# Two cross attentions as unrolled, row-tiled pipelines in a two-layer decoder kernel

## What was changed

The cross attentions lose their hardware loop and the class that did the LayerNorm, and become one unrolled list of iterations over batches, in which five batches stand at different steps. Scores for the softmax run in row tiles of 32 rows (two heads of 16 rows, the other masked to zero in the keys), scores for the maxima in row tiles of 64 rows (four heads). Context, masks and selectors are loaded once; inputs and outputs are read and written in the resident tiles without DMA. Banks 0 to 3 hold the scores, banks 4 and 5 the scores for the maxima, and all other steps take banks 6 and 7 in turn. In the mixing stage the logits are computed in four column tiles of 32, copied, and turned by TensorE.

```diff
+        q = sb("q", [P, QD, KC, SEQ], PD)
+        k = sb("k", [P, QD, KC, HU, CTX], PD)
+        v = sb("v", [P, VD, H, WIDE])
         neg_max = sb("neg_max", [P, TB, H])
         rest = sb("rest", [P, TB, H])
         max_parts = sb("max_parts", [P, TB, P // H, H], BF16)
-        max_t = sb("max_t", [P, SEQ], BF16)
-        probs = sb("probs", [P, H, SEQ])
-        raw = sb("raw", [P, UNITS, SEQ])
+        max_t = sb("max_t", [P, 2, SEQ], BF16)
+        probs = sb("probs", [P, 2, H, SEQ])
+        raw = sb("raw", [P, 2, 2, SEQ])
...
+        def units(i):
+            u = [("pv", 2 * (i - 1) + x) for x in range(2)] if valid(i - 1) else []
+            u += [("q", i + 2), ("kv", i + 2)] if valid(i + 2) else []
+            u += [("tq", 2 * (i - 1) + t) for t in range(TB)] if valid(i - 1) else []
+            u += [("x", i - 2)] if valid(i - 2) else []
+            u += [("ot", i - 1)] if valid(i - 1) else []
+            u += [("mt", i + 1)] if valid(i + 1) else []
+            return u + ([("out", i - 1)] if valid(i - 1) else [])
+
+        ITERATIONS = range(-2, B + 2)
+        order = [unit for i in ITERATIONS for unit in units(i)]
+        bank_of = {unit: 6 + n % 2 for n, unit in enumerate(order)}
+        previous = {unit: order[n - 2] if n >= 2 else None for n, unit in enumerate(order)}
...
+                def prepare(b):
+                    if half:
+                        if b >= 2:
+                            pool.wait_ge(q_done, b - 1)
+                        nc.gpsimd.tensor_copy(xt16[:, b % 2, :, :], core.xt_of(b)).then_inc(x_cast, 1)
+                    else:
+                        nc.gpsimd.tensor_tensor(core.x_of(b), core.x_of(b),
+                                                bo[:, :].unsqueeze(1).to_broadcast([P, TB, D]), ALU.add)\
+                            .then_inc(bias_added, 1)
...
+                def exponentials(b, c):
+                    if b >= 2:
+                        act.wait_ge(pv_done, 2 * (b - 1))
+                    for r in range(4):
+                        act.wait_ge(s_done, 8 * b + 4 * c + r + 1)
+                        h = HC * c + 2 * r
+                        nc.scalar.activation(probs[0:CTX, b % 2, h:h + 2, :],
+                                             PS[0:CTX, r, :].rearrange("p (h n) -> p h n", n=SEQ), ACT.Exp)\
+                            .then_inc(exp_ready, 1)
...
+                    k_from = k_round[:] if half else k_bank(b)
+                    for c in range(KC):
+                        nc.vector.scalar_tensor_tensor(k[:, b % QD, c, :, :],
+                                                       k_from[:, c, :].unsqueeze(1).to_broadcast([P, HU, CTX]),
+                                                       bk[:, c:c + 1], spread(head_mask[:], CTX), ALU.add, ALU.mult)\
+                            .then_inc(k_ready, 1)
...
-                with dve.Fori(0, B - 1) as b:
-                    rest_of(b, True)
-                rest_of(B - 1, False)
...
+                def add_residual(b):
+                    if half:
+                        dve.wait_ge(out_taken, b + 1)
+                        nc.vector.tensor_tensor(out16[:], out_round[:], bo16[:, :].unsqueeze(1).to_broadcast([P, TB, D]),
+                                                ALU.add)
+                        dve.drain()
+                        nc.vector.tensor_tensor(y[:], out16[:], core.x_of(b), ALU.add).then_inc(y_ready, 1)
+                    else:
+                        dve.wait_ge(bias_added, b + 1)
+                        dve.wait_ge(out_done, b + 1)
+                        nc.vector.tensor_tensor(y[:], bank("out", b).rearrange("p (t d) -> p t d", t=TB), core.x_of(b),
+                                                ALU.add).then_inc(out_taken, 1)
                     dve.drain()
                     for t in range(TB):
-                        nc.vector.tensor_tensor(heads(o[:, t, :]), both[:, t, :, 0:DH], spread(rden[:, t, :], DH),
-                                                ALU.mult)
+                        nc.vector.bn_stats(stats[:, t, :], y[:, t, :])
                     dve.drain()
-                    dve.sem_inc(o_ready.sem, 1)
-
-                def rest_of(b, following):
-                    if following:
-                        if half:
-                            cast_inputs(b + 1)
-                        take_qk(b + 1)
-                    normalize(b)
-                    if following:
-                        take_v(b + 1)
-                        maxima(b + 1)
-                    if half:
-                        dve.wait_ge(out_rounded.sem, out_rounded.now(b, 1))
-                        nc.vector.tensor_tensor(out16[:], out_round[:],
-                                                b16["bo"][:, :].unsqueeze(1).to_broadcast([P, TB, D]), ALU.add)
-                        dve.drain()
-                        norm.vector(dve, b, (out_rounded.sem, out_rounded.now(b, 1)), source=out16[:])
-                    else:
-                        norm.vector(dve, b, (out_done.sem, out_done.now(b, 1)))
-
-                if half:
-                    cast_inputs(0)
-                take_qk(0)
-                take_v(0)
-                maxima(0)
-                with dve.Fori(0, B - 1) as b:
-                    rest_of(b, True)
-                rest_of(B - 1, False)
+                    for t in range(TB):
+                        nc.vector.bn_aggr(mean_var[:, t, :], stats[:, t, :]).then_inc(var_ready, 1)
...
+                for i in ITERATIONS:
+                    if half and valid(i + 1):
+                        mask_keys(i + 1)
+                    if valid(i - 2):
+                        add_residual(i - 2)
+                    if valid(i + 1):
+                        maximum(i + 1, 0)
+                        maximum(i + 1, 1)
+                    if half and valid(i + 2):
+                        finish_q(i + 2)
+                    if valid(i + 2):
+                        take_kv(i + 2)
+                    if valid(i + 1):
+                        maximum(i + 1, 2)
+                    if valid(i - 2):
+                        new_x(i - 2)
+                    if valid(i + 1):
+                        maximum(i + 1, 3)
+                        split_maxima(i + 1)
+                    if valid(i - 1):
+                        normalize(i - 1)
...
+                def bank_free(unit):
+                    if previous[unit] is not None:
+                        kind, n = previous[unit]
+                        per = 2 if half and kind == "kv" else 1
+                        pe.wait_ge(released_by[kind], per * (n + 1))
...
+                def scores_for_max(b, u):
+                    t, c = u // KC, u % KC
+                    pe.wait_ge(q_ready, KC * (b + 1))
+                    pe.wait_ge(k_ready, KC * (b + 1))
+                    if UNITS * b + u:
+                        pe.wait_ge(m_used, UNITS * b + u)
+                    if half:
+                        pe.wait_ge(masks_done, 2)
+                        for a in range(2):
+                            mm(PS[:, 4 + a, 0:HU * CTX], core.ident16[:],
+                               mask_qk[:, t, b, :].unsqueeze(1).to_broadcast([P, HU, CTX]), start=True, stop=False,
+                               skip_group_check=True)
                     for a in range(2):
-                        h = HC * c + HU * a
-                        last = mm(PS[:, bank + a, 0:HU * CTX], q[:, c, t * P:(t + 1) * P], k[:, h:h + HU, :],
-                                  start=True, stop=not half, skip_group_check=True)
+                        rows = slice(64 * a, 64 * a + 64)
+                        last = mm(PS[:, 4 + a, 0:HU * CTX], q[rows, b % QD, c, t * P:(t + 1) * P],
+                                  k[rows, b % QD, c, :, :], start=not half, stop=True, skip_group_check=True)
+                    last.then_inc(m_done, 1)
...
+                def scores(b, c):
+                    def to(r, i):
+                        return PS[0:CTX, r, i * SEQ:(i + 1) * SEQ]
+
+                    for i in range(2):
+                        for r in range(4):
+                            if i == 0 and 8 * b + 4 * c >= 4:
+                                pe.wait_ge(exp_ready, 8 * b + 4 * c + r - 3)
+                            rows = slice(32 * r, 32 * r + 32)
+                            mm(to(r, i), k[rows, b % QD, c, 2 * (r % 2) + i, :], q[rows, b % QD, c, :], start=i == 0,
+                               stop=False, skip_group_check=True)
+                    pe.wait_ge(maxt_ready, b + 1)
                     if half:
-                        for a in range(2):
-                            last = mm(PS[:, bank + a, 0:HU * CTX], core.ident16[:],
-                                      mask_qk[:, t, :].unsqueeze(1).to_broadcast([P, HU, CTX]),
-                                      start=False, stop=True, skip_group_check=True)
-                    last.then_inc(s_done.sem, 1)
-
-                def turn_max(b):
```

(208 more changed lines are left out.)

598 lines of the change are left out of this document (244 added, 354 removed).

## The computation

```python
x = _layernorm(x + _L0_xattn_ref(x, ctx_1024, ...))            # float32
x = _layernorm(x + _L1_attn_ref(x, ...))                       # the mixer with its router
x = _layernorm(x + _L1_xattn_ref(x, ctx_1024, ctx_1024, mask_BxS2_if1, ...))   # bfloat16 projections, causal

# cross attention, 16 heads of 16, 77 keys per batch
Q = (query @ Wq.T + bq).reshape(B, SQ, H, Dh).transpose(0, 2, 1, 3)
K = (key_value @ Wk.T + bk).reshape(B, SKV, H, Dh).transpose(0, 2, 1, 3)
V = (key_value @ Wv.T + bv).reshape(B, SKV, H, Dh).transpose(0, 2, 1, 3)
scores = jnp.einsum('bhqd,bhkd->bhqk', Q, K) / scale
weights = jax.nn.softmax(scores, axis=-1)
attn = jnp.einsum('bhqk,bhkd->bhqd', weights, V)
attn = attn.transpose(0, 2, 1, 3).reshape(B, SQ, H * Dh)
return attn @ Wo.T + bo

# router in the mixer: 16 logits per token
h1 = jax.nn.silu(router_feat @ r_w1 + r_b1)
logits = (h1 @ r_w2 + r_b2).reshape(B, L, H, 4)
p = jax.nn.softmax(logits, -1)
```

## Baseline

| | |
|---|---|
| time, median of 3 runs | 2128.44 us (2122.87 to 2132.65) |
| profiled execution, its time | 2129.23 us |
| profiled execution, its span | 2127.5 us |
| TensorE matmul busy | 1641.2 us (77%) |
| VectorE busy | 961.5 us (45%) |
| ScalarE busy | 636.7 us (30%) |
| GpSimd busy | 412.5 us (19%) |
| mean granted TensorE clock | 0.881 |

### Profiler output for the unedited kernel

One profiled execution on the slowest core, in us unless ns is written; L12 is line 12 of the kernel. 1 busy time (PEld: TensorE's weight loads), 2 busy tenths in 40 slices (PEclk: granted clock), 3 DMA queues, 4 the chain that ended last, 5 costly groups with the idle time before them and its releaser, 6 DMA issues. The chain is left out here.

```text
span 2127.5 us, 36400 instructions
## 1 busy us (share of the span) xinstructions
PE 1641.2 (77%) x13334; PEld 1213.3 (57%) x13334; DVE 961.5 (45%) x2400; ACT 636.7 (30%) x1599; POOL 412.5 (19%) x477
## 2 busy tenths in 40 slices
PE   5999999948888599969832658895476546999985
PEld 3667777735555478734312634564254435999984
DVE  3566766723343355567535225534445341222216
ACT  2444444412222165624300114320133301333320
POOL 2445555510000100031200000201000035111112
PEclk9999999979999699979965879876689756999997
DMA  6761111111110400033512330000111164555533
GB/s 209 245 198 44 42 42 44 41 37 34 42 41 31 144 1 1 2 76 95 130 36 50 86 88 11 1 1 0 52 54 56 39 236 133 189 176 183 188 114 115
DMA packets 156728, 175.87 MB, mean 83 GB/s; under 512 B 62104, under 2 KB 128960, under 8 KB 155296
## 3 DMA queue, kind: packets, MB, share of 16 engines
q1 hardware_dynamic: 153168, 164.45, 26.1%
q0 software_dynamic: 3408, 9.38, 1.2%
HBM read 99.07 MB, written 41.16 MB: 66 GB/s over the span
## 5 line engine op out<-in xcount | busy, mean ns | idle before, releaser
L3094 ACT ACTIVATE eb_hidden<-PS,eb_tile_bias 128x128 f32<-128x128 f32 x312 | 89.2, 368 | 225.4 <-PE PS L3333 225.4
L3333 PEld LDWEIGHTS PS<-eb_xt,eb_up 128*128 128x128 f32 x1248 | 153.7, 194 | 4.8 <-DVE eb_xt L3197 0.9
L3333 PE MATMUL PS<-eb_xt,eb_up 128*128 128x128 f32 x1248 | 154.3, 277 | 0.5 <-DVE eb_xt L3197 0.5
L3344 PE MATMUL PS<-eb_down,eb_hidden 128*128 x624 | 147.4, 379 | 0.0
L604 PE MATMUL PS<-XT,sa_wqk 128*128 128x256 f32 x512 | 130.3, 399 | 14.5 <-DMA sa_wqk<-in_sa_wqk 14.5
L455 ACT ACTIVATE sa_probs<-PS,sa_neg_max 128x128 f32<-128x128 f32 (+1 forms) x256 | 104.1, 422 | 71.7 <-DVE sa_neg_max L515 71.2
L3344 PEld LDWEIGHTS PS<-eb_down,eb_hidden 128*128 128x128 f32 x624 | 112.6, 190 | 12.1
L604 PEld LDWEIGHTS PS<-XT,sa_wqk 128*128 128x128 f32 x512 | 94.2, 194 | 36.9 <-DMA sa_wqk<-in_sa_wqk 12.7
L399 POOL TENSOR_TENSOR sa_swapped<-sa_swapped,sa_sin 128x512 f32<-128x512 f32 x64 | 88.2, 1378 | 129.1 <-DMA sa_swapped<-sa_raw 129.1
L3221 DVE TENSOR_SCALAR eb_yrow<-PS,eb_row_weight 128x256 f32<-128x256 f32 x39 | 18.9, 484 | 208.7 <-PE PS L3344 208.7
L3059 POOL DMA_INDIRECT eb_pairs<-eb_yrow,eb_row_to_i x39 | 37.5, 962 | 242.9 <-DVE eb_yrow L3221 242.9
(11 more groups left out here) (458 smaller groups left out, 3611.0 us busy)
## 6 DMA issues: line engine op xcount, KB each, us to landing
eb_up<-in_eb_up SPq DMA_DIRECT2D x39, 1024.0 KB, 5.7
eb_rows_in<-empty_rows SPq DMA_DIRECT2D x18, 1040.0 KB, 7.2
sa_swapped<-sa_raw SPq DMA_DIRECT2D x256, 64.0 KB, 2.0
mp_shifted<-mixer_v_t SPq DMA_DIRECT2D x32, 256.0 KB, 6.3
eb_down<-in_eb_down SPq DMA_DIRECT2D x8, 1024.0 KB, 15.1
eb_xrow<-eb_rows_in SPq DMA_DIRECT2D x39, 130.0 KB, 4.6
eb_pair<-eb_pairs SPq DMA_DIRECT2D x8, 512.0 KB, 4.2
ea_up<-in_ea_up SPq DMA_DIRECT2D x8, 384.0 KB, 7.4
```

The lines of the kernel that those rows point to most:

```text
L3094: nc.scalar.activation(hidden[:, h % 2, m, :], half_banks(h)[:, m, :], ACT.Relu, bias=tile_bias[:, h // 2, n:n + 1])
L3333: last = mm(half_banks(h)[:, m, :], up[:, j % UB, c, (h % 2) * (HB // 2) + m, :], xt[:, j % 2, c, :], start=c == 0, stop=c == KC - 1)
L3344: last = mm(PS[:, 4 + j % 2, a * D:(a + 1) * D], hidden[:, h % 2, m, a * P:(a + 1) * P], down[:, bass.ds(e, 1), (h % 2) * (HB // 2) + m, : ...
```

## Timing with the edit

Change in run time: -5.2%.

The kernel after takes 2019.55 us (median of 4 runs, 2014.08 to 2022.79) against 2130.55 us before (median of 4; the table of before has the first three): a ratio of 0.9481, 95% interval 0.9445 to 0.9517, or 111 us less.

The account below looks back on a forecast made before the run. The prediction took TensorE's instruction stream to pace both cross attentions. Savings of 59 and 43 us over eight batches, about 15 us net from copies and setup, and at most 4 in mixing, stated as about 118, gave 2010 us, range 1965 to 2055.

Parts of the forecast that it names:

- TensorE's stream paces both attentions, and the score work shrinks because disjoint tiles overlap: Cross attentions, per batch: overlapping row tiles cut scores from 9.6 to 2.5 us and scores for maxima from 5.0 to 2.6.
- The ten small steps on two banks and the waits on VectorE leave 20 and 17 us a batch: Cross attentions: shared banks and VectorE waits add 4 to 5 us, leaving 20 us a batch in the first, 17 in second.
- The two attentions gain alike, by the same mechanism: Both cross attentions: shorter TensorE score work saves 7.4 and 5.4 us a batch, 59 and 43 us over eight batches.
- Start and end give another 15 us: Both cross attentions: DMA copies gone and shorter setup, less four partly filled iterations each, net about 15 us gain.
- The mixing stage gives at most 4 us: Mixing stage: 20 narrow matmuls become column tiles, with a further ScalarE copy and a turn; at most 4 us gained.
- The sum: Whole kernel: savings in both cross attentions and the mixing stage total about 118 us, giving 2010 us.
- The strongest other way: Cross attentions: row tiles run serially and two rotating banks serialize TensorE with consumers; about 2145 us; any slower outcome given 0.03.

## Looking back

### Why the prediction was right, and what in it was wrong

The kernel went from 2130.6 to 2019.6 us; 2010 us had been forecast. The main cause is that a batch takes TensorE less time in both cross attentions: by the two traces these stages gave 83 of the 111 us. Another 27.5 us came from the mixing stage, for which 4 us at most had been forecast. There are three gains, each measured in two ways, by the times of kernels (differences of medians) and by the lengths of stages (one trace each); the two differ by 3 to 10 us, so no figure is better than that:

- **Row tiles, four at a time, in the cross attentions: 46 us by the kernels, 49 us by the stages.** With the new order, but zero-padded keys of 128 rows and so no row tiles, the kernel took 2065.9 us; with row tiles it took 2019.6 us. The first attention's stage went from 244.9 to 203.6 us, the second's from 184.3 to 176.3. In the first the float32 scores went from 7.2 to 2.2 us a batch.
- **The new order over batches in the cross attentions: 44 us by the kernels, 34 us by the stages.** Without row tiles the changed kernel was 67 us faster than before (2065.9 against 2133.0 us); 23 us of that is the mixing stage. By the stages nearly all of it is in the second attention (212.0 to 184.3 us, against 250.8 to 244.9 in the first).
- **The mixing stage: 23 us by the kernels** with this part alone (2106.2 against 2128.9 us), **27.5 us by the stages** of before and after.

Point by point:

- *TensorE's stream paces both attentions, and the score work shrinks because disjoint tiles overlap.* Right in mechanism: with the same matmuls all put on the same rows the kernel took 2165.0 us. The overlap had been read off the matmuls of the outputs, which are column tiles (77 rows by 32 columns); for row tiles it was an inference, and it held. But the saving was set too high. The forecast took the scores from 9.6 to 2.5 us a batch and the scores for the maxima from 5.0 to 2.6 us; the rows after are 2.2 and 3.2 us, yet the 9.6 us also held the matmuls that add the maxima, which ran in between. Alone the score matmuls took 7.2 us. In all, TensorE's busy time fell by 5.8 us a batch in the first attention (160.60 to 119.95 us over seven), where 9.5 us had been counted. The Trainium skill ("TensorE: Matmul & The Clock Gate", Part 3: Packing small matmuls — row/col tiling) gives four row tiles of 32 rows, with 512 moving columns, a measured speedup of 3.07. The trace agrees, with 256 columns in float32: 7.2 to 2.2 us is 3.3.
- *The ten small steps on two banks and the waits on VectorE leave 20 and 17 us a batch.* The periods are right, 19.9 and 16.9 us, but in the first attention by luck: TensorE was busy 17.1 us a batch (119.95/7), not 14 to 16, and idle 2.7 us (19.2/7), not 4 to 5. The saving set too high and the waits set too high cancelled.
- *The two attentions gain alike, by the same mechanism.* This was implied and is only half right. In the float32 attention the row tiles matter most: with the new order alone a batch went from 27.4 to 25.0 us, and the tiles brought it to 19.9. In the bfloat16 one the order gives 22.4 to 17.7 us, the tiles only 17.7 to 16.9. In the old loop four tiles at a time gave 36 us by the kernels (2133.0 to 2096.8 us), less than the 46 us they gave in the new order. Which part of the new order does it (copies gone, steps of several batches between each other, other banks) wasn't separated.
- *Start and end give another 15 us.* Wrong, in sign. From a stage's start to the first turned maxima took 34.2 instead of 27.6 us in the first attention and 30.3 instead of 27.4 us in the second; the ends were only 1.4 and 0.1 us shorter. That is 8 us lost. The late start came with the new order, not with the row tiles: without them it was 35.1 us in the first attention. The trace shows one likely reason, which no run tested: TensorE projects the second batch's queries between the first batch's maxima, and at half clock (start, duration; 3.78 us, later on 1.99 us):

```profile
480.72 3.78 PE L1001 MATMUL PS<-XT,ca_wq 128*128 128x256 f32 x8
...
499.71 1.99 PE L1001 MATMUL PS<-XT,ca_wq 128*128 128x256 f32 x8
```

- *The mixing stage gives at most 4 us.* Wrong: 27.5 us by the stage. This is the step that failed. It was priced by counting 20 narrow matmuls, without the row that shows what they took: 31.3 us in four pairs, behind 13.5 us of waiting for the hidden activations. And the gain is mostly not the column tiles that the diff displays, but a wait moved into the loop: the old kernel with nothing but this finer wait, and the loops turned round for it, had a stage of 218.4 us against 238.8; with the column tiles as well it is 209 to 211 us. With the finer wait alone the waiting fell to 1.4 us and the same matmuls to 20.4 us; in one pair of tiles the granted clock of these matmuls was 1.00 instead of 0.64.
- *The sum.* The attentions had been put at 117 us (59 and 43 for eight periods, 15 for start and end) and gave 83; the mixing stage had been put at 4 and gave 27.5. So 34 us too much and 23 us too little cancelled for the most part. Of the 34, 23 are start and end, and 11 are the eighth period, since only seven lie between the first and the last turned maxima (91 us measured). The forecast's terms also add up to 121 us, not to its 118. The total was closer than its reasons were, and that is luck.
- *The strongest other way: tiles that run one after another, about 2145 us.* It didn't happen in this kernel: its disjoint tiles overlapped, and it waited little on the two banks (a period of 19.9 us, of which TensorE was busy 17.1). The price was near what two other kernels took: with the tiles forced onto the same rows 2165.0 us, and with two at a time in the old loop 2144.1 us. But the reason given wasn't theirs: in the first of them TensorE was busy 96% of the first attention, so the banks hardly held it up, and the second doesn't have the two rotating banks. What the forecast lacked was the clock: in the first attention 0.61 and 0.78 in these two runs, 0.90 after and 0.99 before.

### What to carry to other kernels

Try row tiles with as many as fill the array issued back to back: in the old loop of this kernel, which took 2130.6 us, two at a time made it slower (2144.1 us) and four at a time faster (2096.8 us). When matmuls of two kinds run in turns, their rows overlap in time, so a row's busy time is more than what leaving that kind out would save. After a change of matmul shape look at the granted clock of the stage and at a matmul that wasn't touched, before blaming waits. Before pricing a small part of a diff, read its row and its wait: a wait for all blocks in front of a loop over blocks cost the mixing stage 20 us (238.8 against 218.4), and moving it inside is a few lines.

### What the runs showed of the hardware that was not expected

A busier TensorE was not granted a higher clock. In the first attention it was 0.99 in the old loop with full rows, 0.91 with four tiles of 32 rows issued together, 0.78 with two, and 0.61 with one at a time in the new order; TensorE was busy 84%, 79%, 85% and 96% of these stretches. So parts of these stages ran at the lower level of 1.2 GHz while TensorE had work. (At the lower level the same matmuls take longer, so the low clock itself raises these busy shares.) With two tiles at a time the clock fell while the scores ran: in the batch at 605.4 us the first eight score records took 1.09 us at a clock of 1.00, and eight records 4.7 us later 1.99 us at 0.50. Over four tiles sixteen records took 1.10 us, no longer than these first eight. The query projection behind the scores took up to 3.62 us with two tiles at a time, and 1.89 us with four. So in the first attention the clock went with the number of row tiles in flight; why isn't shown, and it is no rule: in the second attention, in bfloat16, it was 0.85 with two tiles in the old loop and 0.79 with four. The old loop with two tiles, in another batch, start and duration:

```profile
577.13 1.99 PE L1120 MATMUL PS<-ca_q,ca_k 32*77 32x256 f32 x8
...
586.63 3.62 PE L1066 MATMUL PS<-ca_xt,ca_wq 128*128 128x256 f32 x8
```

The same code can also be granted different clocks: in a run of the changed kernel that differed only in the later mixing stage, the first attention had 0.86 and a period of 20.6 us, against 0.90 and 19.9 us after.
